# VectorE's top-16 search with its two tiles offset by one operation, in an audio tower of token layer, attention and top-k attention

**Profiler page.** One profiled execution on the slowest core, in us unless ns is written; L12 is line 12 of the kernel. 1 busy time (PEld: TensorE's weight loads), 2 busy tenths in 40 slices (PEclk: granted clock), 3 DMA queues, 4 the chain that ended last, 5 costly groups with the idle time before them and its releaser, 6 DMA issues. The chain is left out here.

```text
span 1382.3 us, 35432 instructions
## 1 busy us (share of the span) xinstructions
PE 1150.8 (83%) x13621; PEld 903.0 (65%) x13621; DVE 1152.6 (83%) x2007; ACT 996.9 (72%) x1675; POOL 243.3 (18%) x623
## 2 busy tenths in 40 slices
PE   6965588889988898889888898888988988888885
PEld 4644367666776677667766677667766776666664
DVE  1123689999999999999999999999999999998883
ACT  1234388778877788778877787778877887877654
POOL 0001301221113110221022211311122201321001
PEclk9978799999999999999999999999999999999997
DMA  2100100010101000010001010101001010100000
GB/s 76 38 0 1 52 19 19 17 47 19 30 19 49 18 26 20 27 45 24 21 14 53 19 30 18 39 25 30 19 24 46 12 31 18 53 19 27 15 17 12
DMA packets 36766, 37.56 MB, mean 27 GB/s; under 512 B 5049, under 2 KB 36473, under 8 KB 36601
## 3 DMA queue, kind: packets, MB, share of 16 engines
q1 hardware_dynamic: 36600, 35.31, 8.3%
HBM read 22.80 MB, written 12.49 MB: 26 GB/s over the span
## 5 line engine op out<-in xcount | busy, mean ns | idle before, releaser
L592 PE MATMUL pair<-stack 98*128 98x128 bf16 (+1 forms) x3072 | 474.6, 247 | 152.2 <-ACT pen L910 104.3
L901 ACT ACTIVATE wT<-pair 128x768 f32<-128x768 f32 x384 | 311.4, 811 | 222.4 <-PE pair L592 220.9
L592 PEld LDWEIGHTS pair<-stack 98*128 98x128 bf16 (+1 forms) x3072 | 270.5, 98 | 281.7 <-ACT pen L910 121.6
L1049 DVE MAX8 top_a<-pair 128x8 f32<-128x746 f32 x384 | 342.3, 932 | 91.7 <-PE pair L592 90.2
L1054 DVE MATCH_REPLACE8 rest<-top_a,pair 128x746 f32<-128x746 f32 x384 | 351.7, 923 | 0.0
L592 PE MATMUL pair<-neg_big,pen 128*128 128x128 bf16 x2304 | 349.1, 220 | 0.0
L910 ACT ACTIVATE pen<-pair,top_b 128x746 bf16<-128x746 f32 x384 | 329.0, 882 | 20.2 <-DVE top_b L1060 1.2
L1060 DVE MAX8 top_b<-rest 128x8 f32<-128x746 f32 x384 | 338.7, 923 | 0.0
L592 PEld LDWEIGHTS pair<-neg_big,pen 128*128 128x128 bf16 x2304 | 226.3, 98 | 31.7 <-issue 2.3
L565 POOL CAST shift<-top_a 128x2 bf16<-128x2 f32 x192 | 37.0, 193 | 896.3 <-DVE top_a L1049 594.1
L592 PE MATMUL pair<-W_cols,wo_cols 128*128 128x128 f32 x1320 | 183.8, 285 | 0.0
(11 more groups left out here) (116 smaller groups left out, 1103.7 us busy)
## 6 DMA issues: line engine op xcount, KB each, us to landing
qk_parts<-parts SPq DMA_DIRECT2D x48, 192.0 KB, 1.9
stack<-qk_parts SPq DMA_DIRECT2D x128, 72.0 KB
stack<-qk_parts SPq DMA_DIRECT2D x128, 48.0 KB
stack<-qk_parts SPq DMA_DIRECT2D x128, 24.0 KB
x_sb<-in_x_dram SPq DMA_DIRECT2D x8, 375.0 KB
out_dram<-res SPq DMA_DIRECT2D x8, 320.0 KB
out_dram<-res SPq DMA_DIRECT2D x8, 53.0 KB
W_rows<-in_L_tok_W_dram SPq DMA_DIRECT2D x1, 320.0 KB, 3.2
```

Source lines behind the costliest of these rows:

```text
L592: return nc.tensor.matmul(o, lhsT=l, rhs=r, start=start, stop=stop, skip_group_check=True)
L901: nc.scalar.activation(wT[:, (i // GROUP) % 2, :, i % GROUP, :].rearrange("p (f k) q -> p f k q", f=2), pair[2][:, :, 0:3 * P].rearrange(" ...
L1049: apart(nc.vector.max(top_a[:, s, :], pair[s][:, :, 0:H2])).then_inc(s_ta, 1)
```

**Starting point.**

- time, median of 3: 1385.78 us
- profiled execution: its own time / its span: 1384.05 / 1382.3 us
- VectorE busy: 1152.6 us (83%)
- TensorE matmul busy: 1150.8 us (83%)
- ScalarE busy: 996.9 us (72%)
- GpSimd busy: 243.3 us (18%)
- mean granted TensorE clock: 0.977
- VectorE idle ahead of `top_a`, 384 searches: 91.7 us, 90.2 of it released by TensorE
- `neg_max` reductions (6 for each front): 50

**Reference program.**

```python
h = batchnorm(relu(conv5(x, W) + b))                    # over all batches
a = layernorm(h); s = softmax((a Wq + bq)(a Wk + bk)^T / sqrt(128))
h = h + s @ a
y = layernorm(h); y = y + depthwise_conv3(y)            # pos_w, pos_b
q, k, v = split(y @ qkv_w.T + qkv_b)                    # 8 heads
logits = q k^T * 128**-0.5
idx = top_k(logits, 16)                                 # per row, per head
out = softmax(logits[idx]) @ v[idx]
return h + out @ wo_w.T + wo_b
```

**Change tried.** On VectorE the period's order was a1 b1 a2 b2 a3 b3 and then all front work (1: `top_a`, 2: `match_replace`, 3: `top_b`, letters for the tiles). It becomes a1, early front work, a2 b1 a3 b2, late front work, b3. On ScalarE tile b's penalty moves to the start of the next period. TensorE computes a step's masked scores in one piece, and the row matmuls, filler and products come after them. The front runs eight places ahead of the steps, not four; its job places shift, the filler counts are others, and the front for a ninth batch is gone, with every job's number taken from a table. The output's store is issued later in the queue.

```diff
-AHEAD = 4
-FIRST, LAST_PERIOD = 14, 62
+AHEAD = 8
+FIRST, LAST_PERIOD = 26, 74
...
-WARM_MID = {30: 2, 34: 2, 42: 2, 44: 2, 46: 2}
-WARM_END = {0: 8, 4: 4, 8: 5, 12: 4, 16: 5, 20: 5, 24: 5, 28: 5, 32: 7, 36: 9, 40: 4, 42: 1, 44: 6}
+WARM_MID = {4: 1, 26: 2, 28: 2, 30: 2, 32: 2, 42: 2, 44: 4, 46: 2}
+WARM_ROWS = {0: 3, 4: 6, 8: 1, 32: 4, 36: 3, 40: 4, 44: 3}
+WARM_END = {4: 1, 8: 1, 12: 1, 16: 1, 20: 1, 24: 1, 32: 2, 34: 1, 40: 1, 42: 1, 44: 3, 46: 1}
...
+def calendar(batches):
+
+    out = [(-1, j, 0) for j in range(-AHEAD, STEPS - AHEAD, 2)]
+    out += [(-1, j, 1) for j in range(-AHEAD, 0, 2)]
+    out += [(0, j, 1) for j in range(0, FIRST, 2)]
+    for b in range(batches):
+        for j in range(FIRST, LAST_PERIOD, 2):
+            front = b + 1 + (j + AHEAD) // STEPS
+            out.append((b, j, front if front < batches else None))
+    return out
...
 # TensorE, period
                 if i is not None:
                     scores(b, i, n)
...
+                if masks is not None:
+                    masked(masks, m)
+                if not late:
+                    job(b, j, "F", front)
+                warm(b, j, front, WARM_MID, ALONE_MID)
                 if i is not None:
                     scores(b, i + 1, n + 1)
...
+                if masks is not None:
+                    masked(masks + 1, m + 1)
+                if late:
+                    job(b, j, "F", front)
...
                     products(g, number)
-                warm(b, j, WARM_END, ALONE_END)
+                warm(b, j, front, WARM_ROWS, ALONE_ROWS)
+                if i is not None:
+                    rows(n)
+                warm(b, j, front, WARM_END, ALONE_END)
+                job(b, j, "G", front)
...
 # ScalarE, period
+                if masks is not None:
+                    penalty(b, masks + 1, m + 1)
+                    weights(b, masks, m)
...
+                    attention_exp(place(j), front)
+                if masks is not None:
+                    weights(b, masks + 1, m + 1)
                 if i is not None:
-                    act.wait_ge(s_row, b * (TPB // 2) + i // 2 + 1)
+                    penalty(b, i, n)
+                    act.wait_ge(s_row, n // 2 + 1)
...
-                    penalty(b, i, n)
-                    penalty(b, i + 1, n + 1)
...
 # VectorE, period
+                if i is not None:
+                    first_eight(0)
+                if front is not None:
+                    early_ops(place(j), front)
+                if ending(b, j, front) is not None:
+                    part2(1, ending(b, j, front))
...
+                if i is not None:
+                    without_them(0)
+                    first_eight(1)
+                    second_eight(0)
+                    without_them(1)
                 if front is not None:
-                    front_ops(place(j), front)
+                    late_ops(place(j), front)
+                if i is not None:
+                    second_eight(1)
```

More of the change, by code:

```diff
@@ L1 @@
+from collections import namedtuple
 from contextlib import ExitStack
@@ L26 @@
 A_AT = tuple(16 + 4 * t for t in range(6))
[L27 to L32, removed]
+LN2_AT = tuple(18 + 4 * t for t in range(6))
+YN_AT, CONV_AT, QK_AT = 40, 42, 44
+PLACES = {(1, "F"): "h_rows0", (1, "G"): "h_rows1", (7, "F"): "xn_cols0", (7, "G"): "xn_cols1",
[3 rows of a table added]
 for _t in range(6):
@@ L52 @@
[L52 to L64, removed]
@@ new lines, with place @@
+NEEDS = {"q0": "xn_cols0", "q1": "xn_cols1", "k0": "xn_cols0", "k1": "xn_cols1", "S0.0": "k0", "S1.0": "k1",
+         "S0.2": "q1", "out0": "o_cols0", "out1": "o_cols1"} | {f"A0.{_t}": f"P1.{_t}" for _t in range(6)}
+assert all(FIRST <= j < LAST_PERIOD and ((j + AHEAD) % STEPS, slot) not in PLACES for j, slot in END)
+Job = namedtuple("Job", "name batch number bank after")
+def place(j):
+    return (j + AHEAD) % STEPS
+def calendar(batches):
[7 more added lines that the diff above has]
+    return out
@@ new lines, in timetable @@
+def timetable(periods):
+    jobs, number, held, last = {}, {}, {}, periods[-1][0]
+    for b, j, front in periods:
+        for at in (j, j + 1):
+            for slot in "FG":
+                if front is not None and (place(at), slot) in PLACES:
+                    name, batch = PLACES[place(at), slot], front
+                elif b >= 0 and (at, slot) in (LAST_END if b == last else END):
+                    name, batch = (LAST_END if b == last else END)[at, slot], b
+                else:
+                    continue
+                n = len(jobs)
+                bank = n % 4 if batch == 0 and b < 0 else slot
+                after = [number[NEEDS[name], batch]] if name in NEEDS else []
+                after += [held[bank]] if bank in held else []
+                if bank == "F" and name.startswith("A0"):
+                    bank = "beside F"
+                else:
+                    held[bank] = n
+                jobs[b, at, slot, front] = Job(name, batch, n, bank, max(after, default=None))
+                number[name, batch] = n
+    return jobs, number
@@ L106, in audio_tower_kernel @@
     RQ = len(PAIRS) * D
-    NF, NE = len(FRONT), len(END)
     qk_parts = nc.dram_tensor("qk_parts", [B, 2, 3, C, NP], BF16, kind="Internal").ap()
[L111 to L123, removed]
+    PERIODS = calendar(B)
+    JOBS, NUMBER = timetable(PERIODS)
     with ExitStack() as ctx:
@@ L290, in parts_free @@
         def parts_free(eng, w, part, fb):
-            if not first(fb):
+            if fb:
                 sem, each = stored(w, part)
                 eng.wait_ge(sem, each * fb)
[L296 to L323, removed]
+        def copied(eng, name, batch):
+            eng.wait_ge(s_drain, NUMBER[name, batch] + 1)
+        def periods(eng_period):
+            before = None
+            for b, j, front in PERIODS:
+                eng_period(b, j, front, before)
+                before = b, j, front
         def steps(b, j, lag):
             i = j - lag
-            if isinstance(b, int) and (b < 0 or (b == 0 and i < 0) or (b == B - 1 and i >= TPB)):
-                return None, None
-            return i, b * TPB + i
@@ L333, in job_at @@
[L333 to L358, removed]
+            n = b * TPB + i
+            return (i, n) if 0 <= n < B * TPB and (b >= 0) else (None, None)
@@ L360, in group_at, with ending, job_bank @@
+        def ending(b, j, front):
+            if place(j) == 0 and (front or (b, j) == (B - 2, STEPS - AHEAD)):
+                return front - 1 if front else B - 1
+            return None
+        def job_bank(job):
+            if job.bank == "beside F":
+                return pair[3][:, 0, 3 * P:4 * P]
+            if job.bank in ("F", "G"):
+                return pair[3][:, "FG".index(job.bank), :]
+            return pair[job.bank // 2][:, job.bank % 2, :]
         def group_at(b, j):
@@ L442, in batch @@
                     load_stack(b, h)
+                    if h == 5 and b:
+                        store_result(b - 1)
                 if b < B - 1:
@@ L550, in values, with period @@
                                             [P, NT, HEADS, D]), ALU.add).then_inc(s_v, 1)
-            def period(b, j, front):
-                if (isinstance(b, int) and b == 0 and j == VALUES_AT - TPB) or j == VALUES_AT and not (
-                        isinstance(b, int) and b == B - 1):
+            def period(b, j, front, before):
+                if b == 0 and j == VALUES_AT - TPB or j == VALUES_AT and b < B - 1:
                     if j == VALUES_AT:
@@ L568, in period @@
                                             ALU.subtract).then_inc(s_shift, 1)
+                if ending(b, j, front) is not None:
+                    last_parts(ending(b, j, front))
                 if front is not None:
                     front_ops(place(j), front)
-                if begun(b) and j == 54:
+                if b >= 0 and j == (54 if b == B - 1 else 56):
                     pool.wait_ge(s_oinv, b + 1)
@@ L584, in period @@
                                                 hT[:, b, 3 * P * f:3 * P * (f + 1)], ALU.add).then_inc(s_res, 1)
-            periods(period, pool)
+            periods(period)
         @block.tensor
@@ L641, in _ @@
             HALF = (range(0, 3), range(3, NT))
+            last_f = []
             def job(b, j, slot, front):
-                name, fb, number = job_at(b, j, slot, front)
-                if name is None:
+                if (b, j, slot, front) not in JOBS:
                     return
-                if name == "none":
-                    pe.wait_ge(s_full, number)
-                    pe.sem_inc(s_full, 1)
-                    return
+                name, fb, number, _, after = JOBS[b, j, slot, front]
                 kind = name.split(".")[0][:-1]
-                bank, back = job_bank(fb, name)
+                bank = job_bank(JOBS[b, j, slot, front])
                 _, group = group_at(b, j - j % 2 - 2)
@@ L657, in job @@
```

(181 more changed lines are left out.)

187 lines of the change are left out of this document (71 added, 116 removed), and 3 rows, old and new, of the table PLACES.

**After the run.** The kernel now needs 2.7% less time.

The changed kernel takes 1347.59 us, the median of four runs (1346.88 to 1348.14), against 1385.63 us for the kernel before in the same session: a ratio of 0.9725, with a 95% interval of 0.9713 to 0.9738, or 38.0 us less. The forecast was 1336 us, with a range of 1314 to 1364 us. The profiled execution after the change has a span of 1344.8 us.

A forecast was written before the change was run, and what follows sets the result against it. The prediction took VectorE to bound the kernel once its scores have started. Wait removed 85 us, plus 5 for the ninth front, less 18 for touching operations and 22 for remaining waits, saves about 50 us: 1336 us, range 1314 to 1364.

The forecast's parts named there:

- 85 us of wait: Steps, VectorE ahead of `top_a`: most of the idle wait for penalty and scores goes, start and end of the steps included.
- 15 to 25 us: Waits left in some periods because PE and ScalarE run in program order; taken as 22 us in the sum.
- 1.9 us of VectorE's work: Tile b's match_replace and second search, put behind tile a's `top_b` to cover the 1.7 us chain.
- a chain of 1.7 us: From tile a's `top_b` to the next `top_a`: penalty (0.86 us), score matmul and hand-overs.
- The places where dependent operations touch: VectorE, where no front work stands between: 0.12 to 0.2 us each, about 14 places a batch, 14 to 22 us lost.
- The ninth front: Dropping the front of a ninth batch saves about 5 us of VectorE.
- the forecast 50 us: Whole kernel: net saving from 85 + 5 - 18 - 22.
- The other side: Steps: fewer filler matmuls lower TensorE's clock, scores come 0.4 us later than the wait removed, about 1,395 us; slower 0.06.

**Why the forecast held, and where its sum was off.**

**The main cause.** The kernel got faster, 1385.63 to 1347.59 us, because VectorE's idle time ahead of `top_a` fell from 91.7 to 24.0 us: `match_replace` and `top_b` of tile b now run while ScalarE makes tile a's penalty and TensorE its next scores. The gain takes three things together.

- VectorE's offset. With the front work moved out around the six searches the changed kernel took 1412.38 us; with the old order of the six put back as well, 1578.35 us.
- The other engines' order. With the offset alone put into the old kernel, and all front work ahead of tile b's `top_b`, it took 1580.87 us. With only tile a's penalty put back behind the row copy on ScalarE the changed kernel took 1401.34 us, and the idle time ahead of `top_a` was 69.6 us.
- The front work between the searches. Those 1412.38 us with it outside are more than the kernel before took, although the idle time ahead of `top_a` was 21.0 us.

No run changed the filler counts, or how far the front runs ahead, by itself.

**That the wait goes: right.** The forecast took 85 us of wait away and left 15 to 25 us. Without the first scores' own wait it was 82.7 us (91.7 less 9.00) and is 18.8 us (24.0 less 5.19): 63.9 us gone, where the forecast's two terms, 85 less 22, give 63.

**Why it goes: right, but with a condition left unsaid.** The forecast laid 1.9 us of VectorE's work over a chain of 1.7 us, as if that chain began when tile a's `top_b` ends. In the old order it would not: with the offset alone the penalty started 1.76 us after `top_b` (743.77 to 745.53), behind an exponent and a row copy that had themselves become late, and the idle time grew to 210.2 us. In the changed kernel it starts 0.03 us after. The forecast named the other engines' order only as a source of small waits; without it the offset made the old kernel 14% slower. Three moves on TensorE and ScalarE, and the filler ahead of the rows, gave the old kernel nearly the new period where no front work runs (5.57 against 5.55 us; 6.10 before), yet it took 1516.61 us in all, as b1 then waited in the periods with front jobs. Which of the changed kernel's new job places mends that stays open.

**The places where dependent operations touch: the price held, the count was too small.** The sum had 18 us: 0.12 to 0.2 us, worked out from `y2b` and `y2T`, 0.04 us apart, for each of about 14 places in each of eight batches. In a period without front work after the change, start and us on VectorE:

```profile
1263.16 0.92 DVE L1055 MAX8 top_a<-pair 128x8 f32<-128x746 f32 x1
1264.17 0.09 DVE L1061 MATCH_VALUE_LOAD rest<-top_a,pair 128x8 f32 x1
...
1265.94 0.92 DVE L1068 MAX8 top_b<-rest 128x8 f32<-128x746 f32 x1
1266.78 0.07 DVE L1061 MATCH_VALUE_LOAD rest<-top_a,pair 128x8 f32 x1
1266.84 0.92 DVE L1061 MATCH_REPLACE8 rest<-top_a,pair 128x746 f32<-128x746 f32 x1
1267.85 0.94 DVE L1068 MAX8 top_b<-rest 128x8 f32<-128x746 f32 x1
```

A value load that needs the operation just ahead starts 0.09 us after its end (1264.08 to 1264.17); one that needs an earlier operation starts 0.08 us before it (1266.86, 1266.78). So each touching pair costs 0.17 us, within the forecast's price. The trace has 150 such places, where the forecast counted about 112; at 0.17 us they cost about 26 us. It had left out the end, where no front is left and each period has two: 53 of the 150 lie there. With the front work moved out from between, so that all 384 pairs touch, the kernel took 1412.38 us, 64.8 us more: 34.0 us of it idle and lost overlap at these places, most of the rest waits of front work for GpSimd.

The Trainium skill's page "VectorE: DVE Perf Modes", section "The DRAIN you can't avoid", says that the next operation does not start until the pipe is empty, that one which is not held starts earlier, and that for eight copies a semaphore after each cost nothing extra. This trace agrees on the early start: an operation that does not need the one just ahead starts 0.08 us before its end. It differs on the semaphore: a pair in which the second waits for the first costs 0.17 us more, and the measurement decides.

**The ninth front: right.** Its VectorE work was put at 5 us; the sums of the reductions, `ln_stats`, `ln_mv` and `xn` fell by 1.5, 0.9, 0.6 and 1.5 us, 4.5 us in all.

**Not in the sum.** Two norms each batch now wait for GpSimd's `ln_rstd`, 6.5 us in the steps, where there was none: the early work comes only one tile after the aggregates that `ln_rstd` needs. VectorE's casts into `parts` take 13.5 us instead of 9.4. With the gaps 8 us dearer, these 10.6 us turn the forecast 50 us into about 31; measured are 38. In the steps a wait of 4.4 us ahead of `ln_mv` went as well; some 2 us are not assigned.

**The other side came in one place only.** It was that TensorE's clock falls with fewer filler matmuls and scores come late. The granted clock was 1.00 or 0.99 in the stretches from 195 to 1095 us. Between 1180 and 1200 us it fell twice, in two stretches of 5 us in which matmuls were busy 3.13 and 2.93 us. Its mean was 0.77 there, with 0.50, the lower of its two levels, in the last 5 us. At the lower level the 48 products took 2.79 us, against 1.52 us at full clock, and two `top_a` waited 0.51 and 1.65 us:

```profile
1188.80 0.94 DVE L1055 MAX8 top_a<-pair 128x8 f32<-128x746 f32 x1 [0.51 <-PE pair L577]
...
1201.68 0.94 DVE L1055 MAX8 top_a<-pair 128x8 f32<-128x746 f32 x1 [1.65 <-PE pair L577]
```

Whether fewer filler matmuls caused this fall is not shown. The price of this side, 1,395 us, does not follow from its own terms: 0.4 us in each of 192 periods beyond the wait removed would be some 77 us above the old time.

**What to carry to other kernels.**

Offsetting two interleaved chains on the engine that sets the pace paid here only where the first chain's next operation on every other engine could start as soon as its input was there. Look for what stands ahead of it in their program order, and for waits inside long groups, before counting the gain. Work that depends on nothing near is best put between two dependent operations, where it fills a gap, and not where its own producer has just begun. And price a dependent pair against an independent pair of the same operations: the loss is the gap and the lost overlap together.

**What the runs showed of the hardware.**

In the kernel after, independent operations of VectorE overlap by 0.08 us, and dependent ones stand 0.09 us apart (`MAX8`, `match_replace`); for two dependent `scalar_tensor_tensor` of the kernel before the gap was 0.04 us.

A cast of VectorE that runs beside a GpSimd operation takes longer. The timeline of the kernel after:

```profile
718.25 1.51 POOL L516 TENSOR_TENSOR rem<-qf,parts 128x746 f32<-128x746 f32 x1
...
719.35 0.81 DVE L1001 CAST parts<-rem 128x746 bf16<-128x746 f32 x1
...
721.90 0.53 DVE L1001 CAST parts<-rem 128x746 bf16<-128x746 f32 x1
```

In the kernel before, where the casts of the steps share no time with GpSimd, two of them:

```profile
1193.17 0.99 DVE L1035 CAST parts<-rem 128x746 bf16<-128x746 f32 x2
```

In the kernel after, the first shares 0.41 us with GpSimd (719.35 to 719.76) and takes 0.28 us longer than the second, which shares none. It is the same in all seven batches of the steps: the cast that shares 0.39 to 0.82 us takes 0.80 to 1.22 us, the other 0.53 us. The Trainium skill's "GPSIMD Engine Reference", section "Specifications", says that GpSimd shares its SBUF interfaces with VectorE and contends with some VectorE instructions; the trace agrees for this cast (0.81 against 0.53 us). With the front work moved out, where none of these casts shares time with GpSimd, two took 0.99 us again; no run took the GpSimd operation itself away.
